# Right sides of the squaring products in a chained matrix exponential: 64 columns for 128

## The edit

Product s takes `ex[:, b, s]` alone as its right side, where it took both matrices of the pair, and writes 64 columns of `p_x`, at s = 0 columns 128 to 191 and at s = 1 columns 320 to 383. It wrote columns 128 to 255 and 256 to 383. The weights are the same, and so are the number of instructions, the semaphores and the view through which DVE reads, `p_ee`.

```diff
                 def chain_step(g, i):
                     j = PER * g + i
                     wait_alone(pe, x_link, START + XL * j, passed)
                     pe.matmul(p_x[:, 0:2 * R], ones[:], row[:], start=True, stop=True)
                     for s in range(2):
-                        x = pe.matmul(p_x[:, (1 + s) * 2 * R:(2 + s) * 2 * R], ex[:, i % B, 1 - s],
-                                      ex[:, i % B].rearrange("p s n -> p (s n)"), start=True, stop=True)
+                        x = pe.matmul(p_x[:, (2 + 3 * s) * R:(3 + 3 * s) * R], ex[:, i % B, 1 - s], ex[:, i % B, s],
+                                      start=True, stop=True)
                     x.then_inc(x_ready, 1)
```

## The program it belongs to

```python
def _L1_cond_ref(x, cond, P, W, b):
    U, _ = jnp.linalg.qr(P)
    v = jax.nn.silu(cond) @ W.T + b
    A = A.at[:, iu, ju].set(v).at[:, ju, iu].set(-v)   # 4 x 64 x 64, skew
    R = expm(A)
    z = jnp.einsum('btn,nd->btd', x, U)
    z_rot = jnp.einsum('btd,bde->bte', z, R)
    return x + jnp.einsum('btd,nd->btn', z_rot - z, U)
```

## The kernel as it stood

| | |
|---|---|
| median of 3 runs | 3272.43 us (3270.54 to 3272.6) |
| profiled execution, its own time | 3273.53 us |
| its span | 3271.9 us, mean granted clock 0.937 |
| TensorE products, busy | 2897.3 us, 89% |
| TensorE weight loads, busy | 2290.1 us, 70% |
| VectorE (DVE), busy | 1639.3 us, 50% |
| ScalarE, busy | 1460.0 us, 45% |
| GpSimd, busy | 1431.7 us, 44% |

### One profiled run, no edit

The page is one execution under the profiler, slowest core; times in us unless marked ns, Lnnn a source line. Parts: engine busy times, 40 slices in busy tenths (PEclk is TensorE's granted clock), DMA queues, the critical chain, the costliest instruction groups (busy, mean ns, idle before and its releaser), DMA issues. The chain is left out here.

```text
span 3271.9 us, 49718 instructions
## 1 busy us (share of the span) xinstructions
PE 2897.3 (89%) x16066; PEld 2290.1 (70%) x16066; DVE 1639.3 (50%) x2847; ACT 1460.0 (45%) x1863; POOL 1431.7 (44%) x1065
## 2 busy tenths in 40 slices
PE   6849889977999999999999957859999999999976
PEld 2137777854665666666666546759999999999975
DVE  3436656546888888888888736521111111111125
ACT  2112222224888888888888835531111111111112
POOL 1222222213888888888888835422222222222210
PEclk8769999987999999999999978879999999999988
DMA  5356556552333333333333256786121121111144
GB/s 169 136 200 219 183 198 225 182 185 58 84 82 89 82 84 88 85 81 88 84 82 88 62 160 202 224 252 201 35 69 35 40 65 35 53 52 35 50 145 140
DMA packets 340330, 378.72 MB, mean 116 GB/s; under 512 B 167008, under 2 KB 230120, under 8 KB 340188
## 3 DMA queue, kind: packets, MB, share of 16 engines
q1 hardware_dynamic: 328494, 354.69, 36.4%
q0 software_dynamic: 4224, 9.44, 1.6%
q10 hardware_dynamic: 7474, 12.68, 1.3%
HBM read 226.82 MB, written 158.93 MB: 118 GB/s over the span
## 5 line engine op out<-in xcount | busy, mean ns | idle before, releaser
L767 POOL TENSOR_TENSOR a_pl<-a_pf,a_ph 128x1024 fp32r<-128x1024 f32 x384 | 912.9, 2396 | 57.8 <-ACT a_pf L850 56.9
L784 DVE TENSOR_REDUCE a_mx<-a_psum_s 128x1 f32<-128x1024 f32 x512 | 625.8, 1222 | 203.2 <-PE a_psum_s L865 194.9
L848 ACT ACTIVATE a_ph<-a_psum_t 128x1024 fp32r<-128x1024 f32 x512 | 525.9, 1027 | 167.0 <-PE a_psum_t L880 148.5
L1482 PE MATMUL m_psum_h<-m_ht,m_w 128*128 128x256 f32 x4032 | 535.2, 284 | 30.3 <-DMA m_w<-w_s 20.9
L1434 POOL TENSOR_TENSOR m_al<-m_af,m_ah 128x256 fp32r<-128x256 f32 x288 | 212.3, 737 | 764.8 <-DVE m_ah L1443 764.8
L1482 PEld LDWEIGHTS m_psum_h<-m_ht,m_w 128*128 128x128 f32 x4032 | 509.4, 190 | 34.0 <-issue 32.6
L1443 DVE CAST m_ah<-m_af 128x256 fp32r<-128x256 f32 x288 | 84.5, 294 | 849.9 <-ACT m_af L1420 849.9
L1496 PE MATMUL m_psum_y<-m_w,m_ah 128*128 128x288 f32 x2304 | 505.4, 296 | 1.4 <-DVE m_y L1460 1.2
L1420 ACT ACTIVATE m_af<-m_psum_h,m_bias 128x256 f32<-128x256 f32 x288 | 137.0, 476 | 816.0 <-PE m_psum_h L1482 816.0
L897 PE MATMUL a_psum_o<-a_ph,a_vs 128*100 128x512 f32 x1024 | 404.9, 395 | 3.7 <-POOL a_pl L767 3.6
L898 PE MATMUL a_psum_o<-a_pl,a_vs 128*100 128x512 f32 x1024 | 403.9, 394 | 0.0
(11 more groups left out here) (218 smaller groups left out, 3088.2 us busy)
## 6 DMA issues: line engine op xcount, KB each, us to landing
a_qs<-q_s SPq DMA_DIRECT2D x192, 144.0 KB
a_ks<-k_s SPq DMA_DIRECT2D x192, 144.0 KB
w_s<-q_ws SPq DMA_DIRECT2D x64, 324.0 KB, 3.4
h_s<-p_ht SPq DMA_DIRECT2D x40, 512.0 KB, 5.2
m_ht<-h_s SPq DMA_DIRECT2D x16, 1280.0 KB
v_s<-q_vo SPq DMA_DIRECT2D x64, 288.0 KB, 2.3
a_vs<-v_s SPq DMA_DIRECT2D x128, 144.0 KB
q_s<-q_qko SPq DMA_DIRECT2D x32, 512.0 KB, 2.7
```

The costliest lines, as they stand in the source:

```text
L767: pool.tensor_tensor(pl[:, s % RING], pf[:, s % RING], raw(ph[:, s % RING]), ALU.subtract).then_inc(lo_pool, 1)
L784: dve.tensor_reduce(mx[:, u % 2, t:t + 1], p_s[:], AX.X, ALU.max).then_inc(s_free, 1)
L848: act.activation(ph[:, s % RING], p_t[:, s % 2], ACT.Exp, scale=SCALE)
L1482: m = pe.matmul(p_h[:, f % RING, 0:GM], w1[:, k, f * P:(f + 1) * P], ht[:, q, a], start=(i == 0), stop=(i == len(PASSES) - 1))
```

## Expected

TensorE was taken to bound the kernel where the change acts; 13 to 14 us saved over 64 steps, less 1.3 for six waiting steps and some for others, left 11.5: 3272.4 - 11.5 = 3260.9, predicted 3261 us, 8 in 10 between 3256 and 3271.

## On the chip

Run time stayed within half a per cent, down by 0.35%.

| | before | after |
|---|---|---|
| median of 7 runs | 3272.43 us (3269.12 to 3277.8) | 3262.41 us (3253.76 to 3269.85) |
| profiled span | 3271.9 us | 3261.3 us |
| TensorE products, busy | 2897.3 us | 2885.8 us |
| first to last chain step, profiled execution | 458.57 us | 450.97 us |
| first product of attention starts at | 734.93 us | 725.98 us |

The ratio of after to before is 0.9965, 95% interval 0.9949 to 0.998. That is 10.0 us between the medians, and 6.5 to 16.7 us by the interval. A single pair of executions says little about 10 us here; what follows counts intervals inside them.

The account below looks back on a forecast made before the run.

Parts of the forecast that it names:

- A record's spacing follows its columns down to 64: Squaring records on TensorE: halving the right side to 64 columns saves 0.050 to 0.055 us a record, 0.20 to 0.22 a step.
- The rival, a fixed time per record of 0.107 us: Squarings on TensorE: issue paces the step, so fewer columns save nothing and 3272 us stays; chance of within 0.2%: 0.20.
- Six steps lie behind a wait for DVE: Chain row product: 6 of 64 steps end in a wait for DVE that would only grow; 1.3 us taken off.
- The waits before the transposes hang on DVE work that moves along with the last squaring.: TensorE's 28.9 us idle before the transposes: the DVE work it awaits shifts with the last squaring; no separate size given.
- The allowance: Chain steps: deduction of 1.3 us for six waiting steps and some for near-waiting ones, from 13 to 14 to 11.5 us.
- The sum of 13 to 14 us: Squarings over all 64 chain steps: total saving at 0.20 to 0.22 us a step, before deductions.
- steps that come close: Chain steps nearly waiting for DVE, assumed to lose part of their saving; "some" taken off, no separate size given.
- The way to a slower kernel: TensorE over the 465 us stage: fewer pauses lower its clock from near 0.95 to 0.92, costing 15 us; slower: 0.04.

## Looking back

### Why the prediction was right, and what it mis-sized

The prediction was 3261 us with a range of 3256 to 3271, against 3272.43 before. Measured were 3262.41 us, 10.0 us less, with a 95% interval of 6.5 to 16.7.

**Main cause.** TensorE streams half the columns in the four records of every step, and in 50 of 56 intervals inside the groups nothing but TensorE's own work stood there. These became 0.18 to 0.23 us shorter, 10.4 us together. The dose shows it as well: with 192 columns instead of 128 the kernel took 9.9 us more, with 64 10.0 us less.

**A record's spacing follows its columns down to 64.** This step of the prediction held. It took 0.110 us from record to record at 128 columns and at most 0.062, near 0.055, at 64, from a 64-column product at half clock; measured was 0.057. The rival, a fixed time per record of 0.107 us, falls. A floor does exist, just below: with 32 columns the following product started only 0.03 us sooner than with 64, and the kernel took 3260.31 us.

**Six steps lie behind a wait for DVE.** Right: TensorE's wait went from 0.51 to 0.73 us and the interval went from 4.82 to 4.84 us. The prediction took these to give nothing, and they gave nothing. With the first step of a group moved one tile ahead, so that no wait was left there, its interval fell by 0.21 us from 128 to 64 columns.

**"The waits before the transposes hang on DVE work that moves along with the last squaring."** This is the step that failed. Six changes of group have such transposes, so it is worth at most 6 x 0.21 = 1.3 us. DVE's work after the squaring does start earlier, but its product of one column, 0.21 us long alone, stretches to 1.15 to 1.4 us until GpSimd's subtraction of V's low part ends, and that is timed by the V product. With dummy products that kept TensorE's clock up at four of these changes, the four were the same within 0.03 us with 64 and with 128 columns. With GpSimd's operation cut to 64 of 576 columns and the first step moved as well, six of the seven changes became 0.15 to 0.21 us shorter.

**The allowance hid it.** The sum of 13 to 14 us less 1.3 for six steps, and some for others, was put at 11.5. The parts that the runs bear out are 10.3 us inside the groups, 10.4 less 0.1 at the six, and at most 0.4 us at the changes of group (0.22 and 0.14 at two of them). The "steps that come close" to waiting for DVE, for which the allowance was meant, did not exist: no other step saved less than 0.18 us.

**The clock.** The way to a slower kernel was a lower granted clock over the whole stage. Its mean did not fall so: both traces have 0.90 to 1.00 in their windows of 50 us. But in this pair of traces it gave back part of the gain, which the prediction had left out. At a change of group TensorE pauses, the clock falls to 1.2 GHz, and in the clearest case it came back about 415 us in both kernels though the work had arrived 2.1 us earlier, which cost 1.16 us at that change. Over seven changes the intervals grew by 2.7 us. With dummy products in the pauses the clock stayed at 2.4 GHz at four of the six changes that have transposes; these four intervals fell from 29.0 to 30.4 us to 27.15, and they were equal in the two kernels. So these 2.7 us are a matter of where the fall and the return of the clock meet the work in one execution. How much of it is in the medians was not measured.

**Luck in the number.** In the profiled pair only 7.6 us of the 10.6 us between the spans lie between the first and the last step: 10.3 us inside the groups less the 2.7 us at their changes. Another 3.2 us were gained behind the last step, where the change does nothing that a run shows, and about made up for the 2.7. That the medians came out at 10.0 us, near the forecast of 11.5, rests in part on such sums; what the runs show is the 10.3 us inside the groups.

### What to carry to other kernels

Price a shorter instruction step by step: subtract those places where another engine's result ends the wait already, and ask of each such result what times it, since an engine that starts earlier may still end with a third engine's operation. A product's columns are worth removing only down to the time of its own weight load, here 64 columns for 64 in f32. Where the same stage has pauses that drop TensorE's clock, read the gain from the intervals that have no pause, and take the others as scatter of 1 us each until many runs are in.

### What the runs showed of the hardware

- A DVE operation on 64 x 1 elements took 0.21 us alone and, in the kernels before and after, 1.15 to 1.49 us beside a GpSimd subtraction of 576 columns, ending within 0.02 us of it. With the subtraction cut to 64 columns it took 0.21 to 0.28 us.
- With 64-column weights in f32 the records of a squaring stood 0.163 us apart at 192 columns, 0.110 at 128 and 0.057 at 64, but still 0.049 in the mean at 32.
- Ten dummy products in a pause of 2.7 us and four in one of 1 us held the granted clock at 1.00 through four of the six changes of group with transposes; with 128 columns the stage from first to last step became 9.9 us shorter with the same useful work. The whole kernel did not gain from it alone (3275.1 us against 3271.79, 128 columns): the MLP's product L1482, whose code was the same, took 969.4 to 974.9 us from first to last record in the four kernels with dummy products and 957.4 to 959.4 in the four without, with twelve unexplained pauses for six.
